# Rows of the second layer norm transposed by DMA, as two fp16 planes

## The chip, the cores and the metric

One core of a Trainium2 chip runs the program. The metric is the device time of one execution in microseconds (us); before the change it is 1265.87 us, the median of three runs from 1264.56 to 1268.11. Five engines work beside each other, each through its own queue of instructions: TensorE (PE) multiplies, VectorE (DVE), ScalarE (ACT) and GpSimd (POOL) do elementwise work, and SyncE (SP) issues DMA transfers. They meet by semaphores.

## The reference

A transformer layer with modulated norms, batch 1, 1024 tokens of width 512, in fp32:

```
mod = silu(c) @ wmod                      # six rows of 512: sa, ca, ga, sb, cb, gb
h = layernorm(x) * (1 + ca) + sa
x = x + ga' * attention(h)                # 32 heads, 8 key heads, causal, sqrt-distance bias
h = layernorm(x) * (1 + cb) + sb          # the second norm: the place of the change
gate, up = h @ Wg, h @ Wu                 # 512 x 1376, 4-bit weights with scales and zeros
x = x + gb' * fp16(gate * sigmoid(gate) * up @ Wd)
```

ga' and gb' are ga and gb with their size held at 0.25 or more.

## The kernel before, in words

Every fp32 product on TensorE is made of three products of a high and a low part (hi and lo), so that each operand has to be split first. The attention runs in a loop over four pairs of key heads. Then comes the stage of the change, and after it the feed-forward part: 11 chunks of up to 128 gate and up columns, each for two halves of 512 tokens, then the down projection.

The order on each engine is the order in which its code is written. `x` lies in eight tiles of 128 tokens by 512 features. The second norm needs features on the partitions, so each tile is transposed in four blocks of 128x128. Between the attention and the first chunk the engines do this, with the lines of the kernel before:

- DVE: dequantises the gate weights of chunk 0 (L967 to L980), takes `rstd` (L814), normalises four tiles into `xn2` (L798, `normalise_rows`), takes the two modulation columns (L1003, L1004), normalises four more. Then `split_rows` for half 0 (cast to `h_hi` at L806, and for even feature blocks the difference `h_lo` at L809), the dequantisation of the up weights of chunk 0, `split_rows` for half 1, and the loop over chunks, which begins with the dequantisation of chunk 1.
- TensorE: the products for the modulation columns (L1077, L1083), `transpose_rows` twice (L1100, 32 blocks into eight PSUM banks), the row product of the gate of the residual (L1091), then the gate and up products of chunk 0 (L1067 to L1069).
- ACT: `layer_norm` (L608) applies scale and shift to each of eight PSUM banks and writes `ln_f2`, a ring of four buffers; then the gate row (L729), the high parts of the weights (L693), and in the loop the sigmoid (L703) and the high part of the gated product (L711).
- POOL: the low parts of the weights (L537), and `h_lo` of the odd feature blocks (L482).
- SP: had issued the loads of the quantised weights of chunks 0 and 1 in the first turn of its loop (L436 to L442) and waits for their buffers to issue those of chunk 2.

Of the kernel before, what the change touches and what calls it, by code (L numbers as in the profile page):

```python
# [30 lines left out]
F16 = mybir.dt.float16  # L31
# [17 lines left out]
ROWS = P // PACK  # L49
MASKED = 1.0e30  # L50
EPS = 1e-5

PAIRS = NKV // 2
UNITS = 2 * NT
# [108 lines left out]
def build(nc, x_in, w_qkv, w_o, qw, sc, zr, c_in, w_mod, sqrt_dist, head_table, ident_in, shift_in, out):  # L163
# [4 lines left out]
    def place(name, shape, dtype, offset=None):  # L168
        size = int(np.prod(shape[1:])) * mybir.dt.size(dtype)
        where = at[0] if offset is None else offset  # L170
        if offset is None:
            at[0] += (size + 31) // 32 * 32
        return nc.alloc_sbuf_tensor_at(name, shape, dtype, offset=where)
# [69 lines left out]
    ln_f2_at = at[0] - LNF * HALF * 4  # L243
    ln_f2 = place("ln_f2", [P, LNF, HALF], F32, ln_f2_at)
    xn2 = place("xn2", [P, XNB, H], F32, ln_f2_at - XNB * H * 4)
    gu_at = at[0]
    gu_hi = place("gu_hi", [P, 2, 2, KT, P], F32R)
    gu_lo = place("gu_lo", [P, 2, 2, KT, P], F32R)
# [54 lines left out]
    std_ready = sem("std_ready")  # L303
    xn_ready = sem("xn_ready")
    xn_moved = sem("xn_moved")
    ln_f_done = sem("ln_f_done")
    h_hi_done = sem("h_hi_done")
    h_lo_dve = sem("h_lo_dve")
# [81 lines left out]
    with block:  # L390


        @block.sync
        def _(sp):
            for t in range(NT):
                if t == NT // 2:
                    sp.wait_ge(mod_loaded[1], 16)
                sp.dma_start(x[:, t, :], x_in[t * P:(t + 1) * P, :]).then_inc(x_in_sem[t], 16)
            wm = w_mod.rearrange("(k p) (m n) -> p m k n", p=P, m=6)


# [24 lines left out]
            sp.wait_ge(wo_ready, PAIRS * 2 * G + 1)  # L426
            sp.dma_start(shifts[:, :], shift_in).then_inc(shifts_loaded, 16)

            def load_gu(c, par, width, count):
                sp.wait_ge(wf_ready, count)  # L430
                alone(sp)
                for m in range(2):
                    cols = bass.ds(c * P, width)
                    for k in range(KT):
                        src = qw[m][k * ROWS:(k + 1) * ROWS, cols]
                        sp.dma_start(q4[:, par, m, k, 0:width],  # L436
                                     src.unsqueeze(1).to_broadcast([ROWS, PACK, width])
                                     ).then_inc(gu_loaded[par], 16)
                    sp.dma_start(s4[:, par, m, :, 0:width],
                                 sc[m][:, cols].unsqueeze(0).to_broadcast([P, KT, width])  # L440
                                 ).then_inc(gu_loaded[par], 16)
                    sp.dma_start(z4[:, par, m, :, 0:width // PACK],  # L442
                                 zr[m][:, bass.ds(c * (P // PACK), width // PACK)].unsqueeze(0)
                                 .to_broadcast([P, KT, width // PACK])).then_inc(gu_loaded[par], 16)

            with sp.Fori(0, NC_FULL // 2) as it:
                for par in range(2):
                    load_gu(it * 2 + par, par, P, it * 4 + (2 * par + 2))
            load_gu(NC_FULL, 0, C_LAST, 2 * NC_FULL + 2)

            def load_down(c):
                par, rows = c % 2, (ROWS if c < NC_FULL else C_LAST // PACK)
                sp.dma_start(qd[0:rows * PACK, par, :],
                             qw[2][c * ROWS:c * ROWS + rows, :].unsqueeze(1).to_broadcast([rows, PACK, H])
                             ).then_inc(d_loaded[par], 16)
                sp.dma_start(sd[:, par, :], sc[2][c:c + 1, :].to_broadcast([P, H])
                             ).then_inc(d_loaded[par], 16)
                sp.dma_start(zd[:, par, :], zr[2][c:c + 1, :].to_broadcast([P, H // PACK])
                             ).then_inc(d_loaded[par], 16)

            sp.wait_ge(x_added, PAIRS * UNITS + 1)
            for c in range(NCH):
                if c >= 2:
                    sp.wait_ge(wf_ready, 4 + 2 * NCH + (c - 1))
                load_down(c)
            for t in range(NT):
                sp.wait_ge(fin_ready, t + 1)
                sp.dma_start(out[t * P:(t + 1) * P, :], fin[:, t % FINB, :]).then_inc(out_stored[t % FINB], 16)
            for i in range(FINB):
                sp.wait_ge(out_stored[i], 16 * (NT // FINB))  # L470
# [109 lines left out]
        def _(act):  # L580
# [18 lines left out]
            def layer_norm(n, scale_col, bias_col, ln_f):  # L599
                for k in range(2 * KT):  # L600
                    half, f = k // KT, k % KT
                    if k == 0:
                        act.wait_ge(cols_ready, n + 1)
                    act.wait_ge(xn_moved, n * NT + (half + 1) * (NT // 2))
                    if k >= LNF:

                        act.wait_ge(*h_lo_done(n, k - LNF))
                    nc.scalar.activation(ln_f[:, k % LNF, :], ps[:, LN_BANK(half, f), :], ACT.Identity,  # L608
                                         scale=mod_cols[:, scale_col, f:f + 1],
                                         bias=mod_cols[:, bias_col, f:f + 1]).then_inc(ln_f_done, 1)  # L610

# [135 lines left out]
        def _(dve):  # L747
# [45 lines left out]

            def normalise_rows(n, half, xn):
                for t in range(half * 4, half * 4 + 4):
                    if t >= XNB:
                        dve.wait_ge(xn_moved, n * NT + t - XNB + 1)
                    dve.tensor_scalar(xn[:, t % XNB, :], x[:, t, :], moments[:, t, 0:1], rstd[:, t:t + 1],  # L798
                                      ALU.subtract, ALU.mult).then_inc(xn_ready, 1)

            def split_rows(n, half, ln_f):
                tok = slice(half * HALF, (half + 1) * HALF)
                for f in range(KT):
                    k = half * KT + f
                    dve.wait_ge(ln_f_done, n * 2 * KT + k + 1)
                    dve.tensor_copy(h_hi[:, f, tok], ln_f[:, k % LNF, :]).then_inc(h_hi_done, 1)  # L806
                    if n == 0 or k % 2 == 0:
                        dve.wait_ge(h_hi_done, n * 2 * KT + k + 1)
                        dve.tensor_tensor(h_lo[:, f, tok], ln_f[:, k % LNF, :], r32(h_hi[:, f, tok]),  # L809
                                          ALU.subtract).then_inc(h_lo_dve, 1)  # L810
# [186 lines left out]
                            ).then_inc(silu_ready, 1)  # L997
            dve.wait_ge(shifts_loaded, 16)
            dequantise_gu(0, 0, P, (0,))
            inverse_std(slice(0, NT), 2, count)  # L1000
            normalise_rows(1, 0, xn2)
            dve.wait_ge(mod_done, 3)
            dve.tensor_scalar(mod_cols[:, 2, :], ps[:, MOD_BANK, 0:KT], 1.0, None, ALU.add).then_inc(gate_step, 1)  # L1003
            dve.tensor_copy(mod_cols[:, 3, :], ps[:, MOD_BANK, KT:2 * KT]).then_inc(gate_step, 1)  # L1004
            dve.wait_ge(gate_step, 8)
            dve.sem_inc(cols_ready, 1)
# [50 lines left out]
        def _(pe):  # L1057
# [182 lines left out]
            pe.wait_ge(pt_split, PAIRS * BLOCKS + 2)  # L1240
            pe.wait_ge(o_split, PAIRS * UNITS + 1)
            modulation_columns(wmod2, (4, 3), mod_rows2, 2)
            transpose_rows(1, 0, xn2)
            pe.wait_ge(cols_ready, 2)
            transpose_rows(1, 1, xn2)
            pe.wait_ge(silu_ready, 2)
            pe.wait_ge(ln_f_done, 2 * KT + GATE_B_BANK + 1)
            modulation_rows(wmod2, 5, GATE_B_BANK, silu_b2)


# [89 lines left out]
```

## Time and profile before

| | before |
|---|---|
| median of three runs | 1265.87 us |
| span of the profiled execution | 1261.3 us |
| PE busy in the span | 1214.9 us |
| DVE busy | 834.5 us |
| ACT busy | 589.3 us |
| POOL busy | 467.6 us |

The profile gives the span from the first to the last instruction of one execution; the median of the runs, which holds what lies around the span too, is 4.6 us longer. The busy shares are averages over all stages. Before the change the stage of the second norm lies between 1040 us, when the attention's last product ends, and some 1075 us, when the loop over chunks runs.

### The profile page before, as it was taken

To read this page: it belongs to the slowest core of one execution; us is meant where nothing else is said; L and a number is where in the kernel's file an instruction comes from. 1 tells how busy PE (TensorE), PEld (TensorE's weight loads), DVE (VectorE), ACT (ScalarE), POOL (GpSimd) and SP (SyncE) were. 2 spreads that over 40 slices of the span, in tenths; PEclk is the share of its full clock that TensorE was granted. 3 is DMA by queue.
4 is the path that set the end of the run, shared out by engine and by line. 5 is a ranking of instruction groups with operands and counts; after the bars stand their busy time and mean duration, and the time that the engine had idled before them with its cause. 6 is when DMAs were issued, how large, how long until landed. Compare 5 with 4: busy or idle time off the path is not lost.

```text
span 1261.3 us, 21390 instructions
## 1 busy us (share of the span) xinstructions
PE 1214.9 (96%) x6220; PEld 1001.3 (79%) x6220; DVE 834.5 (66%) x1932; ACT 589.3 (47%) x1129; POOL 467.6 (37%) x511
## 2 busy tenths in 40 slices
PE   7999999999999999999999999999999998999998
PEld 3878878878788788787887887878878875777776
DVE  6566657764666577646565776465657769888886
ACT  3355545543555455435554554355545553323212
POOL 2443433234434332344343323443433213444421
PEclk9999999999999999999999999999999999999999
DMA  8110001011100010111000101110000051232132
GB/s 279 44 58 26 17 18 51 1 36 37 58 27 17 18 51 1 36 36 59 27 17 18 51 1 36 36 58 27 17 1 1 1 144 39 65 71 66 50 95 78
DMA packets 93391, 55.71 MB, mean 44 GB/s; under 512 B 29820, under 2 KB 82556, under 8 KB 93276
## 3 DMA queue, kind: packets, MB, share of 16 engines
q1 hardware_dynamic: 90588, 49.45, 13.7%
q10 hardware_dynamic: 2688, 4.84, 1.1%
q8 instruction: 58, 0.95, 0.3%
q14 instruction: 57, 0.47, 0.1%
HBM read 52.17 MB, written 2.10 MB: 43 GB/s over the span
## 4 chain that ended last, share of the span: by engine, by line
PE 79%; DVE 12%; issue 4%; ACT 2%; DMA 1%; POOL 1%; DVEq 0%; ACTq 0%; POOLq 0%
PE ps L1067 17%; PE ps L1069 16%; PE ps L1068 16%; PE ps L1178 9%; PE ps L1189 5%; PE ps L1191 5%; PE ps L1190 5%; DVE znib L976 2%; PE ps L1275 1%; PE ps L1276 1%; PE ps L1277 1%; DVE znib L972 1%; DVE dif L978 1%; DVE act L1018 1%; PE ps L1077 1%
## 5 line engine op out<-in xcount | busy, mean ns | idle before, releaser
L507 POOL TENSOR_SCALAR probs<-probs,inv 128x128 f32<-128x128 f32 (+7 forms) x256 | 195.4, 767 | 525.3 <-DVE inv L886 524.5
L642 ACT ACTIVATE probs<-probs,shift,consts 128x128 f32<-128x128 f32 (+7 forms) x256 | 222.1, 868 | 85.2 <-DVE shift L881 80.2
L926 DVE TENSOR_TENSOR pt_lo<-ps,pt_hi 128x512 fp32r<-128x512 f32 x288 | 196.4, 684 | 33.0 <-ACT pt_hi L668 31.8
L668 ACT ACTIVATE pt_hi<-ps 128x512 fp32r<-128x512 f32 x288 | 169.3, 591 | 54.5 <-PE ps L1178 53.8
L874 DVE CUSTOM_DVE_ANT_0 probs<-ps,sdist 128x128 f32<-128x128 f32 (+7 forms) x256 | 191.9, 750 | 2.0 <-PE ps L1069 1.2
L1178 PE MATMUL ps<-ident,probs 128*128 128x128 f32 x1152 | 174.9, 274 | 7.8 <-DVE pt_lo L926 7.2
L1178 PEld LDWEIGHTS ps<-ident,probs 128*128 128x128 f32 x1152 | 142.2, 140 | 47.4 <-DVE pt_lo L926 9.9
L1067 PE MATMUL ps<-k_hi,q_hi 128*128 128x512 f32 (+4 forms) x384 | 148.9, 388 | 2.8 <-DVE low L874 2.8
L1069 PE MATMUL ps<-k_hi,q_lo 128*128 128x512 f32 (+4 forms) x384 | 131.4, 342 | 0.0
L1068 PE MATMUL ps<-k_lo,q_hi 128*128 128x512 f32 (+4 forms) x384 | 131.2, 342 | 0.0
L1069 PE MATMUL ps<-h_hi,w_lo 128*128 128x512 f32 x320 | 126.2, 395 | 4.0 <-issue 4.0
L1067 PE MATMUL ps<-h_hi,w_hi 128*128 128x512 f32 x320 | 127.5, 399 | 2.0 <-DVE q_lo L854 1.3
L1068 PE MATMUL ps<-h_lo,w_hi 128*128 128x512 f32 x320 | 125.8, 393 | 0.0
L854 DVE SCALAR_TENSOR_TENSOR q_lo<-ps,consts,q_hi 128x512 fp32r<-128x512 f32 x64 | 47.9, 751 | 109.9 <-ACT q_hi L629 109.9
L1189 PE MATMUL ps<-pt_hi,v_hi 128*128 128x512 f32 x288 | 119.2, 414 | 0.1
L1191 PE MATMUL ps<-pt_hi,v_lo 128*128 128x512 f32 x288 | 113.4, 394 | 0.0
L629 ACT ACTIVATE q_hi<-ps,consts 128x512 fp32r<-128x512 f32 x64 | 43.8, 688 | 147.6 <-PE ps L1069 147.4
L1190 PE MATMUL ps<-pt_lo,v_hi 128*128 128x512 f32 x288 | 112.7, 391 | 0.0
L500 POOL TENSOR_TENSOR w_lo<-w_raw,w_hi 128x512 fp32r<-128x512 f32 x80 | 103.4, 1293 | 6.7
L1067 PE MATMUL ps<-wo_hi,o_hi 128*128 128x512 f32 x240 | 95.2, 397 | 1.9 <-DVE o_lo L949 1.4
L1069 PE MATMUL ps<-wo_hi,o_lo 128*128 128x512 f32 x240 | 93.9, 391 | 0.0
L1068 PE MATMUL ps<-wo_lo,o_hi 128*128 128x512 f32 x240 | 93.7, 390 | 0.0
(131 smaller groups left out, 2274.7 us busy)
## 6 DMA issues: line engine op xcount, KB each, us to landing
w_raw<-w_qkv_dram SPq DMA_DIRECT2D x80, 256.0 KB, 2.9
wo_raw<-w_o_dram SPq DMA_DIRECT2D x8, 1024.0 KB, 5.3
wmod<-w_mod_dram ACTq DMA_DIRECT2D x4, 1024.0 KB, 9.4
q<-gate_q_dram SPq DMA_DIRECT2D x40, 64.0 KB, 2.3
q<-up_q_dram SPq DMA_DIRECT2D x40, 64.0 KB, 3.5
qd<-down_q_dram SPq DMA_DIRECT2D x10, 256.0 KB, 3.2
x<-x_dram SPq DMA_DIRECT2D x8, 256.0 KB, 3.8
wmod<-w_mod_dram SPq DMA_DIRECT2D x2, 1024.0 KB, 6.5
```

What stands on the lines that cost most here:

```text
L507: pool.tensor_scalar(rows, rows, inv[:, i % 2, g:g + 1], 1.0, ALU.mult, ALU.mult).then_inc(normed, 1)
L642: nc.scalar.activation(rows, rows, ACT.Exp, scale=consts[:, 2, hd, g:g + 1], bias=shift[:, i % 2, g:g + 1], accum_out=rowsum[:, i % 2, g:g ...
L668: nc.scalar.activation(pt_hi[:, b % PT, :], ps[:, T_BANK + b % 2, :], ACT.Copy).then_inc(pt_hi_done, 1)
L874: dve.tensor_tensor_reduce(out=probs[:, i % 2, g, 0:w].rearrange("p (b n) -> p b n", b=nb), in0=ps[:, bank:bank + nb, 0:wb], in1=sdist[:, ...
L926: dve.tensor_tensor(pt_lo[:, b % PT, :], ps[:, T_BANK + b % 2, :], r32(pt_hi[:, b % PT, :]), ALU.subtract).then_inc(pt_split, 1)
L1067: pe.matmul(out_ap, l_hi, r_hi, start=(n == 0), stop=False)
L1068: pe.matmul(out_ap, l_hi, r_lo, start=False, stop=False)
L1069: ins = pe.matmul(out_ap, l_lo, r_hi, start=False, stop=(n == len(terms) - 1))
L1178: ins = pe.transpose(ps[:, T_BANK + b % 2, g * P:(g + 1) * P], probs[:, i % 2, g, s * P:(s + 1) * P], ident[:, :])
L1189: pe.matmul(o, v1, p1, start=(s == 0), stop=False)
L1190: pe.matmul(o, v1, p2, start=False, stop=False)
L1191: ins = pe.matmul(o, v2, p1, start=False, stop=(s == i))
```

## The change

The normalised rows of the second norm no longer go through TensorE and PSUM. DVE splits each normalised tile into two fp16 planes, `x16_hi` (a cast) and `x16_lo` (the rest). SP issues a transposing DMA for each plane of each tile, 16 in all, each of 128x512 fp16 into `xt_hi` or `xt_lo` with 128x4x128. ACT applies scale and shift to `xt_hi`, and DVE adds `xt_lo` times the scale to ACT's result before it splits it. So that the low plane keeps its digits, the rows are made 1024 times larger (`rstd` is multiplied by 1 / X_SCALE) and the scale column that much smaller. The first turn of SP's loop over weight loads is written out ahead of the transposes. TensorE's second pair of `transpose_rows` and its wait for a free PSUM bank go. The first norm stays as it was.

```diff
+X_SCALE = 2.0 ** -10
...
-            with sp.Fori(0, NC_FULL // 2) as it:
+            load_gu(0, 0, P, 2)
+            load_gu(1, 1, P, 4)
+            for t in range(NT):
+                sp.wait_ge(x16_hi_done, t + 1)
+                sp.dma_start_transpose(xt_hi[:, :, t * P:(t + 1) * P], x16_hi[:, t, :]).then_inc(xt_moved[t // 4], 16)
+                sp.wait_ge(x16_lo_done, t + 1)
+                sp.dma_start_transpose(xt_lo[:, :, t * P:(t + 1) * P], x16_lo[:, t, :]).then_inc(xt_moved[t // 4], 16)
+
+            with sp.Fori(1, NC_FULL // 2) as it:
...
-                    act.wait_ge(xn_moved, n * NT + (half + 1) * (NT // 2))
+                    if n == 0:
+                        act.wait_ge(xn_moved, (half + 1) * (NT // 2))
+                    else:
+                        act.wait_ge(xt_moved[half], 16 * NT)
...
+                    tok = slice(half * HALF, (half + 1) * HALF)
+                    nc.scalar.activation(ln_f[:, k % LNF, :],
+                                         ps[:, LN_BANK(half, f), :] if n == 0 else xt_hi[:, f, tok], ACT.Identity,
...
+                    if n == 1:
+                        dve.wait_ge(xn_ready, NT + t + 1)
+                        dve.tensor_copy(x16_hi[:, t, :], xn[:, t % XNB, :]).then_inc(x16_hi_done, 1)
+                        dve.wait_ge(x16_hi_done, t + 1)
+                        dve.tensor_tensor(x16_lo[:, t, :], xn[:, t % XNB, :], x16_hi[:, t, :], ALU.subtract
+                                          ).then_inc(x16_lo_done, 1)
...
+                    if n == 1:
+                        dve.scalar_tensor_tensor(out=ln_f[:, k % LNF, :], in0=xt_lo[:, f, tok],
+                                                 scalar=mod_cols[:, 2, f:f + 1], in1=ln_f[:, k % LNF, :],
+                                                 op0=ALU.mult, op1=ALU.add).then_inc(ln_sum_done, 1)
+                        dve.wait_ge(ln_sum_done, k + 1)
...
+            dve.tensor_scalar(rstd[:, :], rstd[:, :], 1.0 / X_SCALE, None, ALU.mult).then_inc(stat_step, 1)
...
             modulation_columns(wmod2, (4, 3), mod_rows2, 2)
-            transpose_rows(1, 0, xn2)
             pe.wait_ge(cols_ready, 2)
-            transpose_rows(1, 1, xn2)
             pe.wait_ge(silu_ready, 2)
-            pe.wait_ge(ln_f_done, 2 * KT + GATE_B_BANK + 1)
             modulation_rows(wmod2, 5, GATE_B_BANK, silu_b2)
```

On DVE, before the change, the order is this from `rstd` to the first split (`xn_101` is `xn2`, `ln_f_100` is `ln_f2`):

```order
L814 RECIPROCAL rstd<-std 128x8 [waits std_ready]
L798 TENSOR_SCALAR xn_101<-x,moments,rstd 128x512 [waits stat_step]
L798 TENSOR_SCALAR xn_101<-x,moments,rstd 128x512 x3
L1003 TENSOR_SCALAR mod_cols<-ps 128x4 [waits mod_done]
L1004 COPY mod_cols<-ps 128x4
L798 TENSOR_SCALAR xn_101<-x,moments,rstd 128x512 [waits gate_step,xn_moved]
L798 TENSOR_SCALAR xn_101<-x,moments,rstd 128x512 [waits xn_moved] x3
L806 CAST h_hi<-ln_f_100 128x512 [waits ln_f_done]
L809 TENSOR_TENSOR h_lo<-ln_f_100,h_hi 128x512 [waits h_hi_done]
```

Four normalisations stood in a row here, and the second four waited for TensorE to free a buffer. The same place on DVE after the change, the first two tiles of four in the first half of the rows (`x_hi` and `x_lo` are `x16_hi` and `x16_lo`):

```order
L849 RECIPROCAL rstd<-std 128x8 [waits std_ready]
L1036 TENSOR_SCALAR rstd<-rstd 128x8 [waits stat_step]
L822 TENSOR_SCALAR xn_101<-x,moments,rstd 128x512 [waits stat_step]
L826 CAST x_hi<-xn_101 128x512 [waits xn_ready]
L828 TENSOR_TENSOR x_lo<-xn_101,x_hi 128x512 [waits x16_hi_done]
L822 TENSOR_SCALAR xn_101<-x,moments,rstd 128x512
L826 CAST x_hi<-xn_101 128x512 [waits xn_ready]
L828 TENSOR_TENSOR x_lo<-xn_101,x_hi 128x512 [waits x16_hi_done]
```

Each normalisation is followed by a cast and a difference that wait for it, and DVE no longer waits for `xn_moved`. The other place on DVE is the split, here its first half after the change:

```order
L828 TENSOR_TENSOR x_lo<-xn_101,x_hi 128x512 [waits x16_hi_done]
L837 SCALAR_TENSOR_TENSOR ln_f_100<-xt_lo,mod_cols,ln_f_100 128x512 [waits ln_f_done]
L841 CAST h_hi<-ln_f_100 128x512 [waits ln_sum_done]
L844 TENSOR_TENSOR h_lo<-ln_f_100,h_hi 128x512 [waits h_hi_done]
L837 SCALAR_TENSOR_TENSOR ln_f_100<-xt_lo,mod_cols,ln_f_100 128x512 [waits ln_f_done]
L841 CAST h_hi<-ln_f_100 128x512 [waits ln_sum_done]
```

A multiply-add stands ahead of every cast, and the split comes directly behind the last row tile. On SP, after the change, the end of the transposes and what is queued behind them:

```order
L461 DMA_TRANSPOSE xt_hi<-x_hi 128x4x128 [waits x16_hi_done]
L463 DMA_TRANSPOSE xt_lo<-x_lo 128x4x128 [waits x16_lo_done]
L465 UNCONDITIONAL_BRANCH
L465 ISA
L447 ISA [waits wf_ready]
L447 DMA q_118<-gate_q_dram 128x1x128
```

The loads for chunk 2 stand behind all sixteen transposes on SP's queue, as they stood behind those of chunks 0 and 1 before.

## Rows read from the trace of the kernel before

**Rows 1.** The page: busy time, then the chain's shares by engine.
```profile
PE 1214.9 (96%) x6220; PEld 1001.3 (79%) x6220; DVE 834.5 (66%) x1932; ACT 589.3 (47%) x1129; POOL 467.6 (37%) x511
...
PE 79%; DVE 12%; issue 4%; ACT 2%; DMA 1%; POOL 1%; DVEq 0%; ACTq 0%; POOLq 0%
```

**Rows 2.** The chain that ended last from 1049 to 1200 us, by line.
```profile
by line: DVE znib L976 19.6%; issue 19.5%; DVE znib L972 11.2%; DVE dif L978 10.5%; DVE act L1018 10.2%; DVE wf L980 5.8%; DVE act L1023 5.5%; DVE nib L967 4.4%; ACT sig L703 4.3%; DVE h_hi L806 2.6%; DVE xn L798 1.7%; DVE h_lo L809 1.0%; D
```

**Rows 3.** Windows: busy time and count of each engine, clock, DMA.
```profile
core 0: us, PE busy (x) PEld busy (x) DVE busy (x) ACT busy (x) POOL busy (x), PEclk, DMA share, GB/s
1049.00:1075.00 26.00, 21.84 (x100) 15.66 (x98) 23.89 (x35) 10.42 (x15) 11.08 (x8) 1.00 0.16 37
```

**Rows 4.** DVE's waits from 1064 to 1200 us; then timeline rows around one sigmoid.
```profile
DVE act L1018 <- ACT sig L703: 15.0, 11, 1.5
...
1074.52 0.63 ACT L711 ACTIVATE t_hi<-act 128x512 f32 x1 [0.88 <-DVE act L1023]
1075.06 0.58 ACT L703 ACTIVATE sig<-ps 128x512 f32<-128x512 f32 x1
...
1068.88 0.39 PE L1069 MATMUL ps<-h_hi,gu_lo 128*128 128x512 f32 x1
```

**Rows 5.** Timeline of DVE: start, length, line, operation, idle before it.
```profile
1043.81 0.69 DVE L972 TENSOR_TENSOR znib<-z,shifts 128x512 int32<-128x512 int32 x1
...
1046.44 0.19 DVE L814 RECIPROCAL rstd<-std 128x8 f32<-128x8 f32 x1
1046.67 1.91 DVE L798 TENSOR_SCALAR xn<-x,moments,rstd 128x512 f32<-128x512 f32 x4
1048.86 0.16 DVE L1003 TENSOR_SCALAR mod_cols<-ps 128x4 f32<-128x4 f32 x1 [0.28 <-PE ps L1083]
...
1049.45 2.54 DVE L798 TENSOR_SCALAR xn<-x,moments,rstd 128x512 f32<-128x512 f32 x4 [0.36 <-PE ps L1100]
1051.91 0.42 DVE L806 CAST h_hi<-ln_f 128x512 fp32r<-128x512 f32 x1
1052.36 0.69 DVE L809 TENSOR_TENSOR h_lo<-ln_f,h_hi 128x512 fp32r<-128x512 f32 x1
...
1055.66 0.48 DVE L967 TENSOR_SCALAR nib<-q,shifts 128x512 int32<-128x512 int32 x1
1056.06 1.75 DVE L972 TENSOR_TENSOR znib<-z,shifts 128x512 int32<-128x512 int32 x1
...
1059.75 0.42 DVE L806 CAST h_hi<-ln_f 128x512 fp32r<-128x512 f32 x1
...
1064.59 0.48 DVE L967 TENSOR_SCALAR nib<-q,shifts 128x512 int32<-128x512 int32 x1
```

**Rows 6.** Timeline of PE: the transposes that go.
```profile
1048.76 3.95 PE L1100 MATMUL ps<-ident,xn 128*128 128x128 f32 x32
```

**Rows 7.** Single lines: durations in ns, least, median, greatest.
```profile
L798 DVE TENSOR_SCALAR xn<-x,moments,rstd x8: 536/542/1168, 1046.7 to 1051.5; 128x512 f32<-128x512 f32 x8
...
L980 DVE SCALAR_TENSOR_TENSOR wf<-dif,s x22: 559/691/693, 1045.8 to 1183.0; 128x512 f32<-128x512 f32 x20, 128x384 f32<-128x384 f32 x2
```

**Rows 8.** Timeline of POOL: a subtraction beside DVE's unpacking at 1056.06.
```profile
1055.82 1.44 POOL L482 TENSOR_TENSOR h_lo<-ln_f,h_hi 128x512 fp32r<-128x512 f32 x1 [0.97 <-DVE h_hi L806]
```

**Rows 9.** SP's issues; then landing times and the queue's packets.
```profile
1029.24 2.72 SPq L436 DMA_DIRECT2D q<-gate_q_dram  x4
...
q<-gate_q_dram SPq DMA_DIRECT2D x40, 64.0 KB, 2.3
...
s<-up_s_dram SPq DMA_DIRECT2D x10, 128.0 KB, 4.6
...
q1 hardware_dynamic: 90588, 49.45, 13.7%
```

**Rows 10.** Windows near the start: PE's busy time and granted clock.
```profile
24.00:27.00 3.00, 1.09 (x2) 0.49 (x3) 2.90 (x7) 2.23 (x3) 0.00 (x0) 0.93 1.09 336
27.00:30.00 3.00, 3.00 (x5) 1.35 (x4) 2.93 (x5) 0.88 (x2) 1.72 (x2) 0.50 0.42 113
```

More of the change, by code:

```diff
@@ L245, in build @@
     xn2 = place("xn2", [P, XNB, H], F32, ln_f2_at - XNB * H * 4)
+    xt_at = ln_f2_at - XNB * H * 4 - 4 * NT * H * 2
+    x16_hi = place("x16_hi", [P, NT, H], F16, xt_at)
+    x16_lo = place("x16_lo", [P, NT, H], F16, xt_at + NT * H * 2)
+    xt_hi = place("xt_hi", [P, KT, S], F16, xt_at + 2 * NT * H * 2)
+    xt_lo = place("xt_lo", [P, KT, S], F16, xt_at + 3 * NT * H * 2)
+    assert xt_at >= base + 3 * KT * H * 4 + KT * P * 4 + 2 * H * 4
     gu_at = at[0]
@@ L305, in build @@
     xn_moved = sem("xn_moved")
+    x16_hi_done = sem("x16_hi_done")
+    x16_lo_done = sem("x16_lo_done")
+    xt_moved = [sem(f"xt_moved{i}") for i in range(2)]
+    ln_sum_done = sem("ln_sum_done")
     ln_f_done = sem("ln_f_done")
@@ L603, in layer_norm @@
                         act.wait_ge(cols_ready, n + 1)
-                    act.wait_ge(xn_moved, n * NT + (half + 1) * (NT // 2))
+                    if n == 0:
+                        act.wait_ge(xn_moved, (half + 1) * (NT // 2))
+                    else:
+                        act.wait_ge(xt_moved[half], 16 * NT)
                     if k >= LNF:
                         act.wait_ge(*h_lo_done(n, k - LNF))
-                    nc.scalar.activation(ln_f[:, k % LNF, :], ps[:, LN_BANK(half, f), :], ACT.Identity,
+                    tok = slice(half * HALF, (half + 1) * HALF)
+                    nc.scalar.activation(ln_f[:, k % LNF, :],
+                                         ps[:, LN_BANK(half, f), :] if n == 0 else xt_hi[:, f, tok], ACT.Identity,
                                          scale=mod_cols[:, scale_col, f:f + 1],
@@ L795, in normalise_rows @@
                 for t in range(half * 4, half * 4 + 4):
-                    if t >= XNB:
-                        dve.wait_ge(xn_moved, n * NT + t - XNB + 1)
+                    if n == 0 and t >= XNB:
+                        dve.wait_ge(xn_moved, t - XNB + 1)
                     dve.tensor_scalar(xn[:, t % XNB, :], x[:, t, :], moments[:, t, 0:1], rstd[:, t:t + 1],
                                       ALU.subtract, ALU.mult).then_inc(xn_ready, 1)
+                    if n == 1:
[4 more added lines that the diff above has]
+                                          ).then_inc(x16_lo_done, 1)
             def split_rows(n, half, ln_f):
@@ L999, in _ @@
             dequantise_gu(0, 0, P, (0,))
-            inverse_std(slice(0, NT), 2, count)
+            count = inverse_std(slice(0, NT), 2, count)
+            dve.tensor_scalar(rstd[:, :], rstd[:, :], 1.0 / X_SCALE, None, ALU.mult).then_inc(stat_step, 1)
+            dve.wait_ge(stat_step, count + 1)
             normalise_rows(1, 0, xn2)
             dve.wait_ge(mod_done, 3)
-            dve.tensor_scalar(mod_cols[:, 2, :], ps[:, MOD_BANK, 0:KT], 1.0, None, ALU.add).then_inc(gate_step, 1)
+            dve.tensor_scalar(mod_cols[:, 2, :], ps[:, MOD_BANK, 0:KT], 1.0, X_SCALE, ALU.add, ALU.mult
+                              ).then_inc(gate_step, 1)
             dve.tensor_copy(mod_cols[:, 3, :], ps[:, MOD_BANK, KT:2 * KT]).then_inc(gate_step, 1)
```

## The prediction

> **What bounds the kernel now.** I read the page first: TensorE is busy for 96% of the span and 79% of the chain that ended last is TensorE [rows 1]. That is an average over two very different stages. So next I read the chain for the stretch that the change touches, from the second layer norm into the feed-forward loop, grouped by line [rows 2]. There every named piece of size is VectorE's (DVE): the nibble unpacking of the dequantisation (L976, L972, L978), the gating products (L1018, L1023), the casts and differences of the norm. TensorE is not on it by name. The table of windows says the same of 1049 to 1075 us: DVE is busy for 23.89 of 26 us, so at most 2.1 us of it are idle [rows 3]. In the whole of 1064 to 1200 us DVE's only large wait is for ACT's sigmoid, 11 times, 15.0 us in all [rows 4]; its cause is a ring of DVE and ACT work, since ACT must first split the product that DVE has just made and only then takes the next sigmoid, at 1074.52 and 1075.06 [rows 4]. The TensorE product for that sigmoid had begun its last matmul at 1068.88 [rows 4], so TensorE is some 6 us early. What the reader should take from these views: in this stretch a microsecond added to DVE's queue arrives at the end, and a microsecond taken from TensorE doesn't.
>
> The timeline of DVE gives the order of its work there [rows 5]: `rstd` at 1046.44, four rows normalised from 1046.67 in 1.91 us, the two columns of the modulation at 1048.86 after a wait of 0.28, four rows more from 1049.45 after a wait of 0.36, the split of the first half from 1051.91 (ended where the dequantisation of the up weights begins, 1055.66), and the split of the second half from 1059.75 (ended at 1064.59, where the next chunk's dequantisation begins).
>
> **What the change takes away.** TensorE loses 32 transposes, 3.95 us [rows 6], and the wait before the gate's row product. By the first part this is off the path and worth nothing by itself; with it go DVE's two waits, 0.28 + 0.36 = 0.64 us [rows 5], because the modulation columns (ready by 1048.9) are long there when DVE comes to them, and no buffer of `xn2` waits for TensorE any more.
>
> **What it adds to DVE.** Three operations for each of eight tiles, and one small one.
> - A row tile now is normalise, cast to fp16, subtract, each waiting for the one before. Durations: normalising 0.542 [rows 7], the nearest cast 0.42, a subtraction 0.69 [rows 5]. A dependent step starts 0.03 us after the end of the one it waits for, an independent one 0.08 before the end of its predecessor (1051.91 + 0.42 to 1052.36; 1055.66 + 0.48 to 1056.06) [rows 5]. So a tile takes 0.57 + 0.45 + 0.61 = 1.63 us from start to start. Before, four tiles took 1.91, that is (1.91 - 0.54) / 3 = 0.46 each [rows 5, 7]. Added: 8 x 1.17 = 9.4 us.
> - The low plane's multiply-add, eight times 128x512. Its form with an fp16 operand stands in the trace: 0.691 [rows 7], 0.72 with its gap; 8 x 0.72 = 5.8 us, all before the cast that waits for it.
> - The scaling of `rstd` by 1024: 128x8, priced as the reciprocal beside it, 0.19 [rows 5], 0.2 with its gap. The other factor rides in an instruction that exists.
>
> Sum on DVE: 9.4 + 5.8 + 0.2 - 0.64 = 14.8 us. POOL makes five subtractions here up to 1064 us (two of weights, three of the odd feature blocks), and they hold DVE up: an unpacking takes 0.69 alone and 1.75 beside one [rows 5, 8], and DVE's four rows of the second half took 2.54 where the first took 1.91. I leave these holds in, since DVE stays busy throughout; were all five to fall beside work that they don't hold, 4 x 1.06 + 0.63 = 4.9 us would go, which makes 9.9 the lower end. The cast from fp32 to fp16 has no row. From below it is the cast of the same size at 0.42; from above it runs like a two-operand operation, 0.69, 8 x 0.27 = 2.2 us more. I take 0.42, the same kind of instruction with a narrower result. ACT's eight activations read fp16 in SBUF instead of PSUM; they are beside DVE's queue as long as the planes come in time.
>
> **The transposing DMAs.** Sixteen are issued by SP in the order hi, lo of each tile, and ACT's first activation of a half waits for all eight of that half. SP itself was idle then. No row shows such a transfer. SP's plain issues are the nearest: four q loads issued in 2.72 us, 0.68 each; from issue to landing 2.3 us for q and 4.6 for s of 128 KB [rows 9]. Another approach from rows: the queue's 90588 packets took 13.7% of 16 engines over 1261.3 us [rows 1, 9], which is 30.5 ns each; a plane tile in pieces of one 256-byte block row is 512 packets, 512 x 30.5 / 16 = 0.98 us. Call the pace X, and let a transfer land 3 us after its issue, between the two. The first plane is ready at 1046.44 + 0.4 + 0.57 + 0.45 = 1047.9. The eighth transfer lands at 1050.9 + 7X, the sixteenth at 1050.9 + 15X. DVE finishes both halves' rows at 1046.9 + 13.0 + 0.6 (POOL's hold) + 0.4 (columns) = 1060.9, and then needs ACT's first result of half 0, an ACT operation of 0.63 [rows 4] behind the landing. With 3.75 + 2.9 for the split (four multiply-adds more) and 4.1 for the dequantisation it needs half 1 at 1071.6. Both conditions give X at or under 1.34. With 0.68 to 0.98 the transfers are hidden behind DVE's own row work; if that cover goes, DVE's second split (4.84 + 2.9 us) ends 7.7 + 0.63 behind the last landing, and the time is 1050.9 + 15X + 8.3 - 1064.6 = 15X - 5.4 us over before. The lower end of X, 0.68, costs 0 more. The upper end is no overlap at all, each transfer taking the 4.6 us of the slower load: 63.6 us. I take about 1, which is nearest to both estimates, and so 0.
>
> **The sum.** 14.8 us on the profiled execution, whose span of 1261.3 us lies 4.6 under the median of the runs shown, 1265.87; what lies around the span is untouched. The later stretch cannot give it back: the down projection starts when the last of DVE's chunks is through, so it moves as a whole. Forecast 1265.87 + 14.8 = 1280.7 us.
>
> **The rivals.**
> *A: the transfers are paced at 1.34 to 2.2 us.* For it: the margin over the estimate of 0.98 is a third, and all sixteen go through one queue. Against: plain issues run at half the limit. At 2.2 the time is 15 x 2.2 - 5.4 = 27.6 over, 1293.5; just over the limit it merges with the forecast.
> *B: the transposing path serves the transfers one after the other without overlap.* It decides from X = 2.2. At 3 us it is 39.6 over, 1305.5; at 4.6 it is 63.6 over, 1329.5. For it: nothing in this trace shows a transposing transfer overlapped with another. Against: q loads are issued every 0.68 us and land 2.3 us later, so plain transfers overlap [rows 9].
> The Trainium skill, VectorE: DVE Perf Modes, section The three transpose paths, lists 1309 ns for one 128x128 block through the DMA's crossbar; a tile of a plane has four, so if that is a pace and not the length of a single transfer, X would be an estimated 5.2 us and the time some 73 us over, 1339. No row here can show it.
> *C: faster.* If TensorE and not DVE set the start of the feed-forward stage, the 3.95 us would be gained, 1261.9. It decides only if DVE has 14.8 us of idle time between 1046 and 1064; the row gives 2.1 in 26. I give it little.
> *D, inside the forecast: the clock.* TensorE's granted clock fell to 0.50 of full speed at 27 to 30 us after a stretch in which it was busy for 1.09 of 3, [rows 10]; that is 1.2 instead of 2.4 GHz. After the change TensorE has only the gate's row product between the columns at 1054.4 and the first split's end at 1067.5, so it may fall again. A product of twelve matmuls at 0.39 each [rows 4] would then take at most 4.7 us more; with its 6 us of lead the price is 0.
>
> **How the numbers follow.** The forecast 0.62, A 0.20, B 0.12, C 0.03, no change by a mixture 0.03. A change of 0.3%, 3.8 us, is about what can be told from none in this kernel. The forecast's own range is 1275.8 (holds gone) to 1282.9 (slower cast). The range of 8 in 10 reaches from there into A and the edge of B: 1275 to 1298. Faster 0.03, the same 0.03, slower 0.94.
>
> **What would show it.** DVE without a gap from 1046 to about 1079, with casts of 0.42 and multiply-adds of 0.69; the next chunk's unpacking about 14.8 us later than 1064.59; the period of the feed-forward loop unchanged; SP's sixteen issues ended by about 1062 and ACT's first activation before DVE asks for it. A DVE wait for ACT's activation, with ACT waiting for a DMA, means A or B and gives X. I am wrong if the casts run at another duration, if DVE's added time is followed by a smaller wait later, or if the planes are late.

## The result and the profile after

The changed kernel takes 1283.18 us (median of 4 runs, 1280.69 to 1285.17), the kernel before 1265.21 beside it (4 runs, 1263.91 to 1268.11). The ratio is 1.0123 with a 95% interval of 1.0100 to 1.0146 (the two medians alone give 1.0142): slower, as forecast (1280.7). The profiled execution took 1285.17 us with a span of 1283.4.

The page's busy times and the chain's shares, to be set beside [rows 1]:

```profile
PE 1219.4 (95%) x6188; PEld 1003.3 (78%) x6188; DVE 849.7 (66%) x1957; ACT 589.7 (46%) x1129; POOL 470.0 (37%) x511
...
PE 77%; DVE 14%; issue 4%; ACT 2%; POOL 1%; DMA 1%; DVEq 0%; ACTq 0%; POOLq 0%
```

DVE has 15.2 us more busy time in 25 instructions more, and TensorE, though it has 32 matmuls fewer, 4.5 us more; part of its work now runs at a lower clock, as shown below. The chain's share of DVE rises by two points. Up to the loop over chunks DVE has no wait in the stage but one of 0.15 us. Its timeline (columns: start and length in us, line, operation, tiles, shapes, idle time before it), to be set beside [rows 5]:

```profile
1050.73 0.19 DVE L849 RECIPROCAL rstd<-std 128x8 f32<-128x8 f32 x1
1050.96 0.17 DVE L1036 TENSOR_SCALAR rstd<-rstd 128x8 f32<-128x8 f32 x1
1051.17 0.55 DVE L822 TENSOR_SCALAR xn<-x,moments,rstd 128x512 f32<-128x512 f32 x1
1051.75 0.43 DVE L826 CAST x_hi<-xn 128x512 f16<-128x512 f32 x1
1052.21 0.69 DVE L828 TENSOR_TENSOR x_lo<-xn,x_hi 128x512 f16<-128x512 f32 x1
1052.82 0.54 DVE L822 TENSOR_SCALAR xn<-x,moments,rstd 128x512 f32<-128x512 f32 x1
1053.39 1.52 DVE L826 CAST x_hi<-xn 128x512 f16<-128x512 f32 x1
...
1059.22 0.55 DVE L822 TENSOR_SCALAR xn<-x,moments,rstd 128x512 f32<-128x512 f32 x1 [0.15 <-DVE mod_cols L1042]
...
1065.81 0.75 DVE L837 SCALAR_TENSOR_TENSOR ln_f<-xt_lo,mod_cols,ln_f 128x512 f32<-128x512 f16 x1
1066.59 0.43 DVE L841 CAST h_hi<-ln_f 128x512 fp32r<-128x512 f32 x1
...
1072.69 0.48 DVE L1002 TENSOR_SCALAR nib<-q,shifts 128x512 int32<-128x512 int32 x1
...
1076.79 0.74 DVE L837 SCALAR_TENSOR_TENSOR ln_f<-xt_lo,mod_cols,ln_f 128x512 f32<-128x512 f16 x1
...
1078.63 1.77 DVE L837 SCALAR_TENSOR_TENSOR ln_f<-xt_lo,mod_cols,ln_f 128x512 f32<-128x512 f16 x1
...
1084.90 1.53 DVE L1002 TENSOR_SCALAR nib<-q,shifts 128x512 int32<-128x512 int32 x1
...
1093.19 0.68 DVE L1056 TENSOR_TENSOR act<-ps,sig 128x512 f32<-128x512 f32 x1
```

Read from start to start, they give the terms. The starts of before are those of [rows 5] and the loop's first gating product:

```profile
1072.89 0.69 DVE L1018 TENSOR_TENSOR act<-ps,sig 128x512 f32<-128x512 f32 x1
```

| DVE's step | before, us | after, us | added | forecast |
|---|---|---|---|---|
| `rstd`, with its scaling | 0.23 | 0.44 | 0.21 | 0.2 |
| rows of both halves, with the columns | 5.24 | 14.64 | 9.40 | 8.76 (9.4 - 0.64) |
| split of half 0 | 3.75 | 6.88 | 3.13 | 2.9 |
| dequantisation of the up weights | 4.09 | 4.10 | 0.01 | 0 |
| split of half 1 | 4.84 | 8.11 | 3.27 | 2.9 |
| loop, to the first gating product | 8.30 | 8.29 | -0.01 | 0 |
| sum | 26.45 | 42.46 | 16.0 | 14.8 |

The two profiled spans differ by more, 22.1 us. Of that, 4.3 lie before the stage (`rstd` at 1046.44 in [rows 5], at 1050.73 here) and nearly all of the remaining 1.8 in the down projection, where TensorE's granted clock dips in this execution. In windows, the dip is this row, with 0.79 where 1200 to 1283 us have 0.97 in the mean:

```profile
1222.00:1230.00 8.00, 7.77 (x27) 6.21 (x28) 6.53 (x10) 0.92 (x2) 1.46 (x2) 0.79 0.35 84
```

The start doesn't belong to the change by what the other profiles show. There `rstd` lies anywhere from 1048.8 to 1051.9, at 1049.59 and 1051.22 in two versions that still transpose on TensorE, the second of them faster than the kernel before. The profiled execution of the kernel before is a short one: its span is 1261.3 us, where 35 other spans of this kernel, recorded beside the experiments, lie from 1261.4 to 1270.6. An execution's time lies some 1.8 us above its span in these records, so of the 4.6 us between the profiled span and the first median only 1.8 lie around the span, and the rest is this short execution.

The dip in the down projection is not settled. It came again in the second profile of the changed kernel: from the loop's first gating product to the end both took 190.2 us, the kernel before 188.4. Of the kernels below, three have it too (190.1 to 190.8), among them one that still transposes on TensorE, and five don't (188.4 to 188.5), among them four that make the fp16 rows. In every profile TensorE waits some 1.9 us at this place, and in five of eleven the granted clock falls behind that wait. So 16.0 us is the price in the stage; whether the 1.8 belongs to the changed kernel, no run shows.

SP issues the sixteen transposing DMAs back to back (the first two and the last two of the timeline; then transfers by tile, with their number and the median us from issue to landing, and the queue's packets against 90588 in [rows 9]):

```profile
1052.20 1.31 SPq L461 DMA_TRANSPOSE xt_hi<-x_hi  x1
1053.56 1.25 SPq L463 DMA_TRANSPOSE xt_lo<-x_lo  x1
...
1070.59 1.27 SPq L461 DMA_TRANSPOSE xt_hi<-x_hi  x1
1071.90 1.27 SPq L463 DMA_TRANSPOSE xt_lo<-x_lo  x1
...
xt_hi<-x_hi SPq DMA_TRANSPOSE x8, 2.5
...
q1 hardware_dynamic: 99292, 51.55, 14.3%
```

The pace is 1.31 us from issue to issue (1071.90 less 1070.59). ACT's activations wait for the landings, but DVE isn't ready for them yet; the timeline of ACT:

```profile
1063.99 2.93 ACT L631 ACTIVATE ln_f<-xt_hi,mod_cols 128x512 f32<-128x512 f16 x4 [10.81 <-DMA xt_lo<-x_lo]
1074.41 2.93 ACT L631 ACTIVATE ln_f<-xt_hi,mod_cols 128x512 f32<-128x512 f16 x4 [7.49 <-DMA xt_lo<-x_lo]
```

They start 1.8 us before DVE's first multiply-add of half 0 (1065.81) and 2.4 before that of half 1 (1076.79). ACT's wait for the DMA is no cost here, since DVE shows no wait for ACT.

TensorE is now idle or slow for much of the stage. The windows (columns as in [rows 3]), then two products of its timeline:

```profile
1060.00:1070.00 10.00, 4.87 (x8) 1.73 (x6) 9.62 (x18) 2.93 (x4) 1.06 (x1) 0.84 0.52 105
1070.00:1080.00 10.00, 5.41 (x13) 3.89 (x13) 9.65 (x13) 5.21 (x7) 3.42 (x3) 0.50 0.25 54
...
1074.59 0.76 PE L1105 MATMUL ps<-h_hi,gu_hi 128*128 128x512 f32 x1 [9.73 <-issue]
1075.16 0.63 PE L1106 MATMUL ps<-h_lo,gu_hi 128*128 128x512 f32 x1
```

It stood idle for 9.73 us until the first split was done, and its granted clock is 0.50 of full speed, 1.2 GHz, for the ten microseconds after 1070. The products take 0.63 us each, for 0.39 before [rows 4]. DVE stays busy for 9.6 of 10 us in the same windows.

### The profile page after: what moved, and what is told of

It reads as the page before. It is cut to its first block, busy times and chain, and to the rows that moved or that the text cites. A ratio compares the mean times of both kernels' runs of the same rounds, so it can differ in the third digit from the quotient of the medians.

```text
span 1283.4 us, 21326 instructions
## 1 busy us (share of the span) xinstructions
PE 1219.4 (95%) x6188; PEld 1003.3 (78%) x6188; DVE 849.7 (66%) x1957; ACT 589.7 (46%) x1129; POOL 470.0 (37%) x511
## 3 DMA queue, kind: packets, MB, share of 16 engines
q1 hardware_dynamic: 99292, 51.55, 14.3%
q10 hardware_dynamic: 2688, 4.84, 1.0%
## 4 chain that ended last, share of the span: by engine, by line
PE 77%; DVE 14%; issue 4%; ACT 2%; POOL 1%; DMA 1%; DVEq 0%; ACTq 0%; POOLq 0%
PE ps L1105 16%; PE ps L1107 16%; PE ps L1106 16%; PE ps L1216 9%; PE ps L1227 5%; PE ps L1229 5%; PE ps L1228 5%; DVE znib L1011 2%; PE ps L1310 1%; PE ps L1311 1%; PE ps L1312 1%; DVE dif L1013 1%; DVE znib L1007 1%; DVE act L1056 1%; DVE wf L1015 1%
```

## The experiments

My theory: the added time is DVE's, term by term as in the table, and the sixteen DMAs, the TensorE transposes and TensorE's clock cost nothing as they stand. The rivals: the DMAs hold the stage up in some way that DVE's timeline doesn't name (A, B), TensorE's slower start (D), or the run's scatter. The measure that carries the verdicts is the time from `rstd`'s reciprocal to the loop's first gating product on DVE, since it leaves out the start and the down projection: 26.45 us before, 42.46 after. Each kernel ran beside the kernel before on the same chip. All stage times are from one profile each.

| kernel | median us (runs) | ratio to before, 95% | stage us |
|---|---|---|---|
| changed, again | 1283.56 (1282.57 to 1286.99) | 1.0135 [1.0110, 1.0160] | 42.47 |
| no transposing DMAs | 1283.80 (1282.20 to 1284.89) | 1.0130 [1.0107, 1.0153] | 42.38 |
| planes made, not used | 1278.51 (1275.24 to 1280.28) | 1.0085 [1.0065, 1.0105] | 35.71 |
| 24 DMAs | 1293.94 (1289.17 to 1296.33) | 1.0201 [1.0176, 1.0226] | 51.35 |
| high plane alone | 1271.55 (1268.45 to 1275.40) | 1.0030 [1.0016, 1.0044] | 30.10 |
| 32 DMAs of half the size | 1303.77 (1299.26 to 1305.32) | 1.0267 [1.0244, 1.0290] | 61.02 |
| 8 DMAs of twice the size | 1282.59 (1281.74 to 1283.45) | 1.0113 [1.0049, 1.0177] | 42.40 |
| TensorE kept busy | 1284.83 (1284.24 to 1288.80) | 1.0136 [1.0115, 1.0157] | 42.47 |
| ACT casts the high part | 1265.20 (1262.11 to 1268.46) | 0.9975 [0.9963, 0.9986] | 23.20 |

In the medians the same differences come out. A kernel's median less that of the kernel before beside it differs from its stage less 26.45 by at most 1.3 us, over differences from -3.0 us (ACT casts the high part) to 35.5 (32 DMAs); only the 8 DMAs, with two runs, are 2.4 off.

**The changed kernel again**, without an edit, beside the next ones.

> The changed kernel once more, as it is, so that the other kernels have it on their own chip. Theory A (VectorE's queue): the stage from the reciprocal of the norm to the first unpacking of chunk 1 takes 34.2 us against 18.2 before, 16.0 more, in every execution. Theory S (start): the 3.6 us by which the first profile was late before the stage, and the 1.7 us by which its down projection was longer, are scatter of the start-up loads and of the clock and not the change; then this profile shows other values there and the median lies 16 to 18 us over before. If they belong to the change, both come again.

The stage took 42.47 us, as in the first profile to 0.01. On this chip the median lies 15.6 us over that of the kernel before (1283.56 less 1268.01, 11 runs), on the first chip 18.0; the stage's 16.0 lies within both intervals (16.0 / 1268 is 1.3%). Of theory S one half came out: `rstd` started at 1048.84, 1.9 us earlier than in the first profile. The other didn't, since the down projection was as long again; 16.0 + 1.8 would lie within both intervals too.

**No transposing DMAs.** SP issues none, ACT and DVE read the untransposed planes, so the transposition is left out; every operation of DVE and ACT keeps its shape.

```diff
-            for t in range(NT):
-                sp.wait_ge(x16_hi_done, t + 1)
-                sp.dma_start_transpose(xt_hi[:, :, t * P:(t + 1) * P], x16_hi[:, t, :]).then_inc(xt_moved[t // 4], 16)
...
-                        act.wait_ge(xt_moved[half], 16 * NT)
+                        act.wait_ge(x16_lo_done, 4 * (half + 1))
...
-                        dve.scalar_tensor_tensor(out=ln_f[:, k % LNF, :], in0=xt_lo[:, f, tok],
+                        dve.scalar_tensor_tensor(out=ln_f[:, k % LNF, :], in0=x16_lo[:, k, :],
```

> Leaves the sixteen transposing DMAs out: ScalarE and VectorE read the untransposed planes of the same size instead, everything else stays. Theory A (VectorE's queue is the whole cost and the transfers are hidden): the same time as the changed kernel, within 1 us, 16 to 18 us over before. Theory B (the transfers, paced at 1.31 us on SyncE, set a part of it): 3 us or more below the changed kernel, up to the 4 us by which the last of them lands after the last row is made.

42.38 us: 0.08 less. ACT now starts half 0 at 1058.91, some 6.7 us before DVE's first multiply-add at 1065.56, and this is worth nothing. In the timeline of ACT of this kernel:

```profile
1058.91 2.93 ACT L626 ACTIVATE ln_f<-x_hi,mod_cols 128x512 f32<-128x512 f16 x4 [5.97 <-DVEq L1039]
```

So nearly all of the 16.0 us is there without the DMAs, and A and B fall for sixteen of them.

**Planes made, not used.** To the kernel before, with its transposes on TensorE, only DVE's casts and differences of the rows are added.

```diff
+                    if n == 1:
+                        dve.wait_ge(xn_ready, NT + t + 1)
+                        dve.tensor_copy(x16_hi[:, t, :], xn[:, t % XNB, :]).then_inc(x16_hi_done, 1)
+                        dve.wait_ge(x16_hi_done, t + 1)
+                        dve.tensor_tensor(x16_lo[:, t, :], xn[:, t % XNB, :], x16_hi[:, t, :], ALU.subtract
+                                          ).then_inc(x16_lo_done, 1)
```

> The kernel before, with only the casts to fp16 and the subtractions added on VectorE (their planes are not used); TensorE still transposes. Theory A: 8 x 1.17 = 9.4 us less the waits of 0.6 us that they cover, so 8.8 over before. Theory T (what counts is that the rows go another way): within 2 us of before, since TensorE still has the rows as early as it did for each tile but one subtraction.

35.71 us, 9.26 over before; the row part of the changed kernel is 9.40. TensorE's 3.95 us of transposes [rows 6] are still there in this kernel and gone in the changed one, and the price of the rows is the same: taking them away returned nothing. The two ends of this kernel's stage on DVE:

```profile
1049.59 0.19 DVE L825 RECIPROCAL rstd<-std 128x8 f32<-128x8 f32 x1
...
1085.30 0.68 DVE L1029 TENSOR_TENSOR act<-ps,sig 128x512 f32<-128x512 f32 x1
```

**The high plane alone.** The low plane, its DMAs and its multiply-adds are left out.

```diff
-                        dve.wait_ge(x16_hi_done, t + 1)
-                        dve.tensor_tensor(x16_lo[:, t, :], xn[:, t % XNB, :], x16_hi[:, t, :], ALU.subtract
...
-                        dve.scalar_tensor_tensor(out=ln_f[:, k % LNF, :], in0=xt_lo[:, f, tok],
```

> The changed kernel without its low plane: eight subtractions, eight multiply-adds and eight of the sixteen transposing DMAs go, so the norm's rows keep fp16 precision only. Theory A (VectorE's queue): 8 x 0.61 for the subtractions and 8 x 0.78 for the multiply-adds, 11.1 us less in the stage, 23 in place of 34.2 and 5 over before. The remaining 8 transfers at 1.31 us end earlier still and cost nothing. Theory B (transfers): half of them gone, and whatever they cost with them; since leaving all of them out changed nothing, I expect nothing from that.

30.10 us, 12.4 less than the changed kernel. The rows lose 5.98 of it and the two splits 6.37 (3.13 and 3.24). The timeline of DVE shows why the rows lose more than eight subtractions of 0.61:

```profile
1049.23 0.55 DVE L820 TENSOR_SCALAR xn<-x,moments,rstd 128x512 f32<-128x512 f32 x1
1049.81 0.43 DVE L824 CAST x_hi<-xn 128x512 f16<-128x512 f32 x1
1050.15 0.54 DVE L820 TENSOR_SCALAR xn<-x,moments,rstd 128x512 f32<-128x512 f32 x1
```

A tile takes 0.92 us here and 1.64 in the changed kernel, 0.72 less: the next tile's normalising starts 0.09 before the cast ends (1050.15 against 1049.81 + 0.43), while the subtraction, which needs the cast's result, started 0.03 after its end. Putting in a step that waits costs its own time and the overlap that was there.

**24 DMAs.** Each high plane is transposed a second time into a spare buffer, and ACT waits for those as well.

```diff
+                sp.dma_start_transpose(xt_dup[:, :, t * P:(t + 1) * P], x16_hi[:, t, :]).then_inc(xt_moved[t // 4], 16)
...
-                        act.wait_ge(xt_moved[half], 16 * NT)
+                        act.wait_ge(xt_moved[half], 24 * NT)
```

> The changed kernel with the transposing DMA of each high plane issued twice (the second into an unused buffer), 24 in place of 16. The limit of theory A: at a pace of 1.31 us the 24th is issued 23 x 1.31 = 30.2 us after the first and lands 2.5 us later, 8.9 us after VectorE would have asked for the second half: 8.9 us over the changed kernel, all of it a wait of VectorE for ScalarE and of ScalarE for the DMA. If the transfers had much room left: 0 to 2. If they already decided the time: 8 x 1.31 = 10.5.

51.35 us, 8.9 over the changed kernel, and DVE names where:

```profile
1070.04 0.75 DVE L839 SCALAR_TENSOR_TENSOR ln_f<-xt_lo,mod_cols,ln_f 128x512 f32<-128x512 f16 x1 [4.20 <-ACT ln_f L633]
...
1085.71 0.75 DVE L839 SCALAR_TENSOR_TENSOR ln_f<-xt_lo,mod_cols,ln_f 128x512 f32<-128x512 f16 x1 [4.61 <-ACT ln_f L633]
```

The two waits, 4.20 + 4.61, are 8.8 of the 8.9 us. This is what rival A would have looked like, and it shows that the measure sees the DMAs when they are late.

**32 DMAs of half the size, 8 of twice the size.** The same bytes in other portions: 128x256 each, then two tiles in one of 128x1024, with the planes laid out to suit and ACT and DVE reading them in four pieces of 128.

```diff
-                sp.dma_start_transpose(xt_hi[:, :, t * P:(t + 1) * P], x16_hi[:, t, :]).then_inc(xt_moved[t // 4], 16)
+                for c in range(2):
+                    sp.dma_start_transpose(xt_hi[:, 2 * c:2 * c + 2, t * P:(t + 1) * P],
+                                           x16_hi[:, t, c * 256:(c + 1) * 256]).then_inc(xt_moved[t // 4], 16)
```

> The changed kernel with each transposing DMA cut into two of 128x256, 32 in all with the same bytes. What sets the pace of 1.31 us? If it is the bytes or blocks, each half takes about 0.65 and the time stays that of the changed kernel. If it is a fixed cost of an issue, each half takes 1.31 again, the last lands some 31 x 1.31 + 2.5 = 43 us after the first issue where VectorE asks at 24.6 less 0.8, so 19 us over the changed kernel. With 0.6 fixed and 0.35 per half, 0.95 each: 8 over.

```diff
-            for t in range(NT):
+            for t in range(0, NT, 2):
...
+                sp.dma_start_transpose(xt_hi[:, t * KT:(t + 2) * KT, :],
+                                       x16_hi[:, t:t + 2, :].rearrange("p t h -> p (t h)")).then_inc(xt_moved[t // 4], 16)
```

> One transposing DMA carries a plane of two tiles (128x1024 instead of 128x512), so 8 are issued for the 16 of the changed kernel, with the same bytes. Theory (a fixed cost of an issue, about 1.3 us whatever the size): each issue takes about 1.3 us, SP spends some 10.5 us on them instead of 21 and is idle between pairs. Rival (the issue costs by its bytes, and the 128x256 ones were at a floor): about 2.6 us each, 21 us in all. The time is that of the changed kernel in either case, 42.5 us from the statistics to the first gating product, as long as the first pair has landed when VectorE asks for ln_f; a slower landing of the larger transfer would show as a wait of VectorE there.

61.02 us with 32 and 42.40 with 8. SP's timeline of the 32 (a row holds two issues), and the landing by tile:

```profile
1055.49 2.53 SPq L466 DMA_TRANSPOSE xt_lo<-x_lo  x2
1058.07 2.53 SPq L462 DMA_TRANSPOSE xt_hi<-x_hi  x2
...
xt_hi<-x_hi SPq DMA_TRANSPOSE x16, 2.4
```

The same of the 8:

```profile
1058.20 1.23 SPq L461 DMA_TRANSPOSE xt_hi<-x_hi  x1
1059.47 1.33 SPq L464 DMA_TRANSPOSE xt_lo<-x_lo  x1
...
xt_hi<-x_hi SPq DMA_TRANSPOSE x4, 3.2
```

An issue holds SP for some 1.25 us with 256 columns (2.53 for two), 1.27 with 512 and 1.23 to 1.35 with 1024, so its price is one of the issue and not of the bytes. Half the size made the stage 18.6 us longer, nearly all of it in two waits of DVE for ACT (8.95 and 9.48). Twice the size left SP idle between the pairs, and the planes came earlier though each issue waits for a second tile and lands after 3.2 us instead of 2.5. ACT with 8:

```profile
1062.71 2.93 ACT L634 ACTIVATE ln_f<-xt_hi,mod_cols 128x512 f32<-128x512 f16 x4 [9.56 <-DMA xt_lo<-x_lo]
1069.66 0.81 ACT L634 ACTIVATE ln_f<-xt_hi,mod_cols 128x512 f32<-128x512 f16 x1 [4.02 <-DMA xt_lo<-x_lo]
```

It starts 3.1 us before DVE's first multiply-add of half 0 (1065.78) where it had 1.8 with 16, and half 1 some 7 us ahead where it had 2.4. The stage is no shorter, since DVE had no wait to lose; what was won is cover.

**TensorE kept busy.** 28 small products on the identity follow the gate's row product.

```diff
+            for _ in range(28):
+                pe.matmul(ps[:, M_BANK, 0:P], ident[:, :], ident[:, :], start=True, stop=True)
```

> The changed kernel with 28 matmuls of 128x128 on the identity behind the gate's row product, which fill most of TensorE's wait for the first split (their result is not used). Theory A: TensorE is early in this stage, so keeping it busy moves the granted clock of 1070 to 1080 us from 0.50 towards 1.00 and the time by nothing, within 1 us. Theory C (the clock after TensorE's wait is part of the loss): 2 to 4 us less than the changed kernel.

42.47 us, no change. The same window of this kernel:

```profile
1070.00:1080.00 10.00, 7.05 (x38) 5.97 (x36) 9.61 (x15) 3.51 (x6) 3.15 (x2) 0.83 0.38 58
```

The edit did only part of what it was to do: the granted clock in the window is 0.83 for 0.50, but the added products end 2.95 us before the split is done, and its first products still take 0.63 us each and reach 0.39 only from 1079.24 on. So this run alone doesn't settle the theory C named above. The price of the slow clock is bounded from the other side by the table of the result: 8.29 us in the loop against 8.30 with TensorE at full speed.

**ACT casts the high part.** A version after the theory: it leaves the transposes on TensorE and takes work from DVE instead. ACT writes `h_hi` itself from the same PSUM bank as `ln_f`, DVE's eight casts go, and two of DVE's dequantisations are moved ahead of the differences; the first turn of DVE's loop is written out for that, and ACT's high part of the up weights moves along.

```diff
+                    if n == 1:
+                        tok = slice(half * HALF, (half + 1) * HALF)
+                        nc.scalar.activation(h_hi[:, f, tok], ps[:, LN_BANK(half, f), :], ACT.Identity,
+                                             scale=mod_cols[:, scale_col, f:f + 1],
+                                             bias=mod_cols[:, bias_col, f:f + 1]).then_inc(h_hi_done, 1)
...
-                    dve.wait_ge(ln_f_done, n * 2 * KT + k + 1)
-                    dve.tensor_copy(h_hi[:, f, tok], ln_f[:, k % LNF, :]).then_inc(h_hi_done, 1)
+                    if n == 0:
+                        dve.wait_ge(ln_f_done, n * 2 * KT + k + 1)
+                        dve.tensor_copy(h_hi[:, f, tok], ln_f[:, k % LNF, :]).then_inc(h_hi_done, 1)
...
+            dequantise_gu(0, 0, P, (1,))
             split_rows(1, 0, ln_f2)
-            dequantise_gu(0, 0, P, (1,))
+            dequantise_gu(0, 1, P, (0,))
             split_rows(1, 1, ln_f2)
```

> A version of the kernel before that takes work from VectorE instead of adding it: TensorE transposes as before, ScalarE writes the high part of the second norm straight from PSUM (eight activations more, at 0.69 us), VectorE's eight casts go, and its dequantisation of the up weights and of chunk 1's gate weights fills its waits for ScalarE. Theory A: the second norm's part of VectorE's queue gets 8 x 0.35 = 2.8 us shorter, with the holds by POOL up to 5; the first gating product comes 3 to 5 us earlier after the reciprocal than 26.45, and the time is 3 to 5 us below before. Theory P (TensorE or the transposes bound the start of the feed-forward part): no gain, or a loss where ScalarE is late.

23.20 us, 3.25 less than before, and a ratio of 0.9975 [0.9963, 0.9986]: faster than the kernel before by 0.25%, some 3.2 us, and so than the changed one. The eight casts that went held DVE for 3.1 us, by the kernel before: four at 0.45, with a difference behind that waits for them [rows 5], and four at some 0.33, with an independent operation behind, as here (1055.33 to 1055.66 in [rows 5]):

```profile
1052.97 0.76 DVE L806 CAST h_hi<-ln_f 128x512 fp32r<-128x512 f32 x2
1053.76 1.64 DVE L809 TENSOR_TENSOR h_lo<-ln_f,h_hi 128x512 fp32r<-128x512 f32 x1
1055.33 0.41 DVE L806 CAST h_hi<-ln_f 128x512 fp32r<-128x512 f32 x1
```

The stage in one window, before and then in this kernel: DVE has 2.9 us less of work and ACT 4.9 us more.

```profile
1046.44:1072.89 26.45, 22.18 (x105) 15.43 (x103) 24.75 (x40) 10.41 (x15) 9.89 (x7) 1.00 0.15 33
1051.22:1074.42 23.20, 19.13 (x88) 12.98 (x86) 21.88 (x32) 15.34 (x23) 10.20 (x7) 0.93 0.18 38
```

The casts and the new order were not run apart; the size fits the casts alone.

## Why the prediction was right, and where its sizes were off

- *DVE bounds the stage: right.* What the runs added to or took from DVE's queue here came out in the stage and in the medians, and what was taken from TensorE (its transposes) or given to it (the 28 products) did not.
- *The rows, 8.76 net: 9.40.* The step of 1.63 us for a tile was right (1.64), and so was the unknown cast, 0.43 for the 0.42 taken. Of the 0.64 that the term is short, 0.46 is POOL's hold: one cast took 1.52, a hold of 1.09, where I had carried over the 0.63 of the row before. Another 0.15 is the wait behind the modulation columns (at 1059.22).
- *The low plane's multiply-add, 5.8: 6.4.* This is the mis-sized duration: 0.75 us in the trace where I took the 0.69 of L980 [rows 7]. That row's two tensors are both fp32, and I named it a form with an fp16 operand, which it isn't. 8 x 0.06 = 0.5 us. The nearer row stood in the same trace: L854 takes its scalar from a column of a tile, as the multiply-add does, while the scalar of L980 is a constant. It took 0.75 with fp32 tensors alone (one of them in PSUM):

```profile
L854 DVE SCALAR_TENSOR_TENSOR q_lo<-ps,consts,q_hi x64: 742/751/753, 40.0 to 972.6; 128x512 fp32r<-128x512 f32 x64
```

So the 0.06 need not come from the fp16 operand; no run took the two apart.
- *The scaling of `rstd`, 0.2: 0.21.* Right. With the two above the sum is 16.0 instead of 14.8. The medians of 1283.18 and 1283.56 lie in the range, 0.3 and 0.7 us above the forecast's own part of it.
- *The transposing DMAs, X about 1, so 0: the term right, the pace not.* X is 1.31 us, close under my limit of 1.34. In the runs the limit was a little further off: by the measured landing of 2.5 us for my 3 and with DVE 0.6 and 0.9 us later than forecast, ACT had 1.8 and 2.4 us where its own operation takes 0.81, which leaves 1.0 us over 7 and 1.6 over 15 transfers, so a limit of about 1.41, by this estimate. The sign that I gave for it, SP's issues ended by about 1062, failed: they ended at 1073.17, 22.4 us after `rstd` and not 15.6. That a cover so thin still held was luck of the sizes; my two estimates (0.68 and 0.98) were both below the truth, because a plain issue and the engines' time for packets both miss what SP pays for this kind of issue. The count of packets was close (99292 less 90588 is 544 for each transfer, for my 512), but it doesn't set the pace, since issues of a half and of twice the size hold SP as long.
- *Rival B falls.* A transfer lands 2.5 us after its issue and the next is issued 1.31 after it, so they overlap. The Trainium skill, VectorE: DVE Perf Modes, section The three transpose paths, lists 1309 ns for a 128x128 block of bf16. As a pace per block the trace disagrees: X is 1.31 us for four blocks where that reading made it an estimated 5.2, and one issue carries two, four or eight blocks here for 1.23 to 1.35 us. That 1309 ns and the 1.31 us from issue to issue are the same thing, no run shows.
- *Rival C falls* with the rows that cost the same beside TensorE's transposes. *D was right as priced:* the clock halved in the place named, and the stage doesn't show it; the lead of TensorE was cover enough. The fall of the clock in the down projection it did not name.
- *What would show it.* The loop didn't change: from its first gating product to that of the last chunk it took 118.6 us in both kernels. DVE's waits for the sigmoid are of the same size, now 1.4 us each, against 15.0 in 11 [rows 4]. The view of DVE's waits from 1090 to 1200 us:

```profile
DVE act L1056 <- ACT sig L727: 12.5, 9, 1.5
```

What stays open is the scatter of the start, some 3 us between profiles of kernels that are alike there, and the clock's dip in the down projection, which both profiles of the changed kernel have; no run took either apart.

## What to carry to other kernels

Before work is moved from one engine to another, read which of them waits at that place: TensorE was 96% busy over the span and had 6 us to spare in this stage, so taking 32 transposes from it returned nothing, and the casts, differences and multiply-adds that replaced them cost 16 us on DVE. Where a stage is bound by one engine, look for an idle neighbour that already touches the same data (ACT here) and give it a whole operation. A transposing DMA was priced by its issues here, from 128x256 to 128x1024: make each as large as the wait for its data allows (8 in place of 16 gave 1.3 us more cover for the first half and over 4 for the second), and compare the sum of issues with the work that hides them.

## What was not expected of the hardware

- The price of a transposing DMA on its issuing engine hardly depends on its size: 1.25 us with 128x256 fp16, 1.27 with 128x512, 1.23 to 1.35 with 128x1024; the landing grew from 2.4 to 2.5 and 3.2 us. A plain q load was issued in 0.68 [rows 9].
- An operation of DVE that depends on the one before costs more than its length when it is put between two that overlapped: 0.72 us for a subtraction of 0.69 with the steps at 0.61, as the high plane alone shows.
- `scalar_tensor_tensor` took 0.75 us with an fp16 and an fp32 operand and a column as scalar, 0.75 with two fp32 operands and a column (L854), and 0.69 with two fp32 operands and a constant (L980); the cast from fp32 to fp16 took 0.43, as the one to fp32r.
